# Four fused layers on eight cores: work of s5, graph attention, ssm and ff2 placed on other engines, both batches' key products in one, all orders new

### What does this kernel compute?

```python
# x: (16, 256, 256); every layer takes x and the condition, and gives the next x
# layer 0: s5 (a linear state space scan over the tokens), then a gated MLP "ff0" (256 -> 1024 -> 256)
xs = associative_scan(a * b + u)                 # s5, 64 complex states
x = x + gate_a * (2 * (xs @ Cc).real + D_diag * u)
x = x + gate_ff * (gelu(h @ W1 + b1) @ W2 + b2)
# layer 1: graph attention "gat", twice (d = 0, 1), keys are the first 20 tokens
self_feat = vcq @ W_self.T + b_self
qh = self_feat @ Wq[d].T + bq[d]                 # 16 heads of 16
kh = self_feat[:, :20] @ Wk[d].T + bk[d]
w = softmax(qh . kh / 4 + label_bias)            # over 20 keys, for each head
output += einsum(w, kv, Wout[d]) + bout[d]
x = x + relu(output)
# layer 2: gated MLPs "ssm" (256 -> 256 -> 256) and "ff2" (256 -> 512 -> 256), each on a layer norm
# layer 3: attention "att", then MLP "ff3" (256 -> 1024 -> 256)
```

### What does the change do?

- s5: the two wave tables and their sum go from VectorE to GpSimd, into a buffer of their own; the four normalised rows go from VectorE (subtract, multiply) to ScalarE (scale and bias, with a new small product -mean/std on VectorE); the states, the gated product and the residual go by tile, not by batch, and of batch 1 the states and the residual are made by GpSimd.
- gat: the key products of both batches are one set of products of 40 columns (`hT[:, :, k, 0:NONGT]`), after both batches' `gat_self`; the bias is added to all keys in one operation (`gat_keys`), and GpSimd applies the head mask, one operation for a batch (before: four for a batch on VectorE). The remainder of self_feat, the low key copies and the shift by the maximum go from VectorE to GpSimd; the high key copies and the second query bias go to ScalarE.
- ssm and ff2: ScalarE applies the gelu once, into a buffer in SBUF (`gt`) and not back into the bank; VectorE rounds it by a copy, then subtracts. The bank is free for the next use when the gelu has read it.
- GpSimd takes the remainder of each weight piece in two halves, with waits that place some of them.
- The products of zeros stand one by one at other places; the loads, and all five engines' lists, have a new order.

The diff, cut to its core:

```diff
@@ GpSimd
-            def piece_lo(i, after=None):
+            def piece_lo(i, h, after=None):
                 pool.wait_ge(w_hi_ready, i + 1)
                 if after is not None:
                     pool.wait_ge(*after)
-                pool.tensor_tensor(piece(w_lo, i), w_ring[:, i % RING, 0:PIECES[i][2]], piece(w_hi, i),
+                half = slice(h * PIECES[i][2] // 2, (h + 1) * PIECES[i][2] // 2)
+                pool.tensor_tensor(piece(w_lo, i)[:, half], w_ring[:, i % RING, half], piece(w_hi, i)[:, half],
                                    ALU.subtract).then_inc(w_lo_ready, 1)
...
+            def gat_sf_lo(b):
+                pool.wait_ge(ga["sf_hi"], b + 1)
+                pool.tensor_tensor(h_lo[:, b, :, :], hT[:, b, :, :], h_hi[:, b, :, :], ALU.subtract)\
+                    .then_inc(ga["sf_lo"], 1)
...
+            def gat_KB(b):
+                pool.wait_ge(ga["keys"], b + 1)
...
+                pool.tensor_tensor(KB[b][:, :, :, :], keys[:, b, :, :].unsqueeze(2).broadcast_to([P, 4, HPK, NONGT]),
+                                   head_mask[:, :, :].unsqueeze(1).broadcast_to([P, 4, HPK, NONGT]), ALU.mult)\
+                    .then_inc(ga["KB"], 1)
+
+            def gat_shift(b, t):
+                i = T * b + t
+                pool.wait_ge(ga["smax"], i + 1)
+                s = sco[b][t]
+                pool.tensor_tensor(s[:, :, :], s[:, :, :],
+                                   smax[:, i, :].unsqueeze(2).broadcast_to([P, 2 * HEADS, NONGT]), ALU.subtract)\
+                    .then_inc(ga["s_shifted"], 1)
...
+            gat_sf_lo(0)
+            piece_lo(8, 0, after=(x_ready["ff0"], 3))
+            piece_lo(8, 1)
+            piece_lo(9, 0)
+            gat_kv_lo(0)
+            gat_sf_lo(1)
+            gat_KB(0)
+            gat_KB(1)
+            gat_kv_lo(1)
+            piece_lo(9, 1)
+            gat_shift(0, 0)
+            piece_lo(10, 0)
+            gat_shift(0, 1)
             gat_weigh(0, 0)
+            piece_lo(10, 1, after=(s5["z_ready"], 1))
+            gat_shift(1, 0)
             gat_weigh(0, 1)
+            gat_shift(1, 1)
             gat_weigh(1, 0)
             gat_weigh(1, 1)
@@ ScalarE
+            def s5_rows(i):
+                act.wait_ge(neg_mean_ready, i // T + 1)
+                act.activation(xn[:, i, :], X[:, i, :], ACT.Identity, bias=neg_mean[:, i:i + 1], scale=rstd[:, i:i + 1])\
+                   .then_inc(xn_ready, 1)
...
                 for i in range(2):
-                    act.activation(bank[:, i * NTOK:(i + 1) * NTOK], bank[:, i * NTOK:(i + 1) * NTOK], MLPS[n][1],
+                    to = gt[:, u % HBANKS, i, :] if n in ("ssm", "ff2") else bank[:, i * NTOK:(i + 1) * NTOK]
+                    act.activation(to, bank[:, i * NTOK:(i + 1) * NTOK], MLPS[n][1],
                                    bias=col(f"{n}_b1", 2 * j + i)).then_inc(g_ready, 1)
@@ TensorE
-            def gat_k(b):
-                pe.wait_ge(ga["sfT"], b + 1)
+            def gat_k():
+                pe.wait_ge(ga["sfT"], B)
...
-                        group(OUT[b][:, 256 + g * NONGT:256 + (g + 1) * NONGT],
-                              [(w_gat_k[:, k, d * D + m * P:d * D + (m + 1) * P], hT[:, b, k, 0:NONGT])
+                        group(OUT[0][:, 256 + g * B * NONGT:256 + (g + 1) * B * NONGT],
+                              [(w_gat_k[:, k, d * D + m * P:d * D + (m + 1) * P], hT[:, :, k, 0:NONGT])
                                for k in range(K)], ga["k_psum"] if g == 3 else None)
@@ VectorE
+            def hidden_round(n, b, j):
+                u = use(n, b, j)
+                for i in range(2):
+                    dve.wait_ge(g_ready, 2 * u + i + 1)
+                    dve.tensor_copy(g_hi[b][:, 2 * j + i, :], gt[:, u % HBANKS, i, :]).then_inc(g_round_ready[u % HBANKS], 1)
...
-            def gat_KB(b):
-
-                dve.wait_ge(ga["k_psum"], b + 1)
-                for g in range(4):
-                    stt(KB[b][:, g, :, :],
-                        OUT[b][:, 256 + g * NONGT:256 + (g + 1) * NONGT].unsqueeze(1).broadcast_to([P, HPK, NONGT]),
-                        col("bk", g), head_mask[:, :, :], ALU.add, ALU.mult).then_inc(ga["KB"], 1)
...
+            def gat_keys():
+
+                dve.wait_ge(ga["k_psum"], 1)
+                a = COLS["bk"][0]
+                made = OUT[0][:, 256:256 + 4 * B * NONGT].rearrange("p (g b m) -> p b g m", g=4, b=B)
+                dve.tensor_tensor(keys[:, :, :, :], made, cols[:, a:a + 4].unsqueeze(1).unsqueeze(3)
+                                  .broadcast_to([P, B, 4, NONGT]), ALU.add).then_inc(ga["keys"], B)
@@ SyncE, the loads
             load(cols[:, :], A["cols"], L["small"])
+            load(X[:, T:NT, :], A["x"][1], L["x1"])
             load(X[:, 0:T, :], A["x"][0], L["x0"])
-            load(X[:, T:NT, :], A["x"][1], L["x1"])
             load(wmod_a[:, :, :], A["wmod_a"], L["wmod_a"])
+            load_piece(0)
             load(s5_b[:, :, :, :], A["s5_b"], L["s5_b"])
-            load_piece(0)
             load(wmod_r[:, :, :], A["wmod_r"], L["wmod_r"])
...
```

More of the change, by code:

```diff
@@ L156, in build_program @@
         w_gat_k = sb("w_gat_k", [P, K, 2 * D])
+        keys = sb("keys", [P, B, 4, NONGT])
         w_qpart = sb("w_qpart", [P, K, D])
@@ L307, in build_program @@
         g_ready, g_hi_ready = sem("g_ready"), sem("g_hi_ready")
+        g_round_ready = [sem(f"g_round_ready_{i}") for i in range(HBANKS)]
         hid_psum = [sem(f"hid_psum_{i}") for i in range(HBANKS)]
@@ L354, in tile_steps, with wait_g_hi @@
             return sum(1 + 2 * BANKS[e] for e in names[:names.index(n) + 1])
+        rounded = use("ssm", 0), use("ff3", 0)
+        def wait_g_hi(eng, u, n):
+            first, end = rounded
+            if first <= u < end:
+                eng.wait_ge(g_round_ready[u % HBANKS], 2 * ((u - first) // HBANKS) + n)
+            else:
+                eng.wait_ge(g_hi_ready, 2 * (u if u < first else u - end + first) + n)
         def wait_hidden(eng, u):
@@ L511, in _ @@
             inv_stds("ssm", 0)
-            piece_lo(12, after=(xn_ready, 10))
+            piece_lo(11, 0, after=(xn_ready, 10))
+            piece_lo(11, 1)
+            piece_lo(12, 0)
             inv_stds("ssm", 1)
-            piece_lo(13, after=(xn_ready, 11))
+            piece_lo(12, 1, after=(x_ready["ssm"], 2))
             inv_stds("ff2", 0)
+            piece_lo(13, 0)
             inv_stds("ff2", 1)
@@ L518, in _ @@
             inv_stds("att", 1)
+            piece_lo(13, 1, after=(xn_ready, 19))
             inv_stds("ff3", 0)
-            piece_lo(14)
+            piece_lo(14, 0, after=(h_lo_ready, 18))
+            piece_lo(14, 1, after=(x_ready["s5"], 2))
             inv_stds("ff3", 1)
@@ L649, in gat_self_hi, with gat_kv_hi, gat_q1 @@
                 act.activation(h_hi[:, b, :, :], hT[:, b, :, :], ACT.Copy).then_inc(ga["sf_hi"], 1)
+            def gat_kv_hi(b):
+                act.wait_ge(ga["sf_hi"], b + 1)
+                act.activation(kv_hi[b][:, :, :, :],
+                               h_hi[:, b, :, 0:NONGT].unsqueeze(2).broadcast_to([P, K, HPC, NONGT]), ACT.Copy)\
+                    .then_inc(ga["kv_hi"], 1)
+            def gat_q1(b):
+                act.wait_ge(ga["q_psum"], 2 * b + 2)
+                for k in range(K):
+                    act.activation(QT[b][:, 1, k, :], XT[b][:, k * NTOK:(k + 1) * NTOK], ACT.Identity,
+                                   bias=col("bq", K + k)).then_inc(ga["q1_ready"], 1)
             def gat_q0(b):
@@ L1503, in _ @@
+            up("ff2", 1, 1, "hi", 0)
+            up("ff2", 1, 1, "h_lo", 0)
+            down_bias("ff2", 1, 1)
+            up("ff2", 1, 0, "w_lo", 1)
+            still("ff2", 0)
+            up("ff2", 1, 1, "hi", 1)
+            up("ff2", 1, 0, "h_lo", 1)
+            up("ff2", 1, 0, "hi", 1)
+            up("ff2", 1, 1, "w_lo", 1)
+            up("ff2", 1, 1, "h_lo", 1)
+            up("ff2", 1, 0, "h_lo", 0, last=True)
+            up("ff2", 1, 1, "w_lo", 0, last=True)
             transposes("att", 0)
@@ L1832, in input_lo @@
                                   h_hi[:, b, :, :].rearrange("p k n -> p (k n)"), ALU.subtract).then_inc(h_lo_ready, K)
+            def hidden_round(n, b, j):
+                u = use(n, b, j)
+                for i in range(2):
+                    dve.wait_ge(g_ready, 2 * u + i + 1)
+                    dve.tensor_copy(g_hi[b][:, 2 * j + i, :], gt[:, u % HBANKS, i, :]).then_inc(g_round_ready[u % HBANKS], 1)
             def hidden_lo(n, b, j):
                 u = use(n, b, j)
-                dve.wait_ge(g_hi_ready, 2 * (u + 1))
+                wait_g_hi(dve, u, 2)
                 dve.wait_ge(g_ready, 2 * (u + 1))
-                dve.tensor_tensor(g_lo[b][:, 2 * j:2 * j + 2, :].rearrange("p m n -> p (m n)"), PS[2 + u % HBANKS][:, :],
+                full = PS[2 + u % HBANKS][:, :]
+                if n in ("ssm", "ff2"):
+                    full = gt[:, u % HBANKS, :, :].rearrange("p m n -> p (m n)")
```

(9 more changed lines are left out.)

850 lines of the change are left out of this document (427 added, 423 removed).

### What did one profiled run look like?

How to read it: one execution, slowest core, us unless ns; L and a number is a source line. 1 busy time by engine, 2 the same in 40 slices (tenths; PEclk the granted TensorE clock), 3 DMA queues, 4 the chain that set the end, 5 groups by cost and what they waited for, 6 DMA issues and landing times.

```text
span 167.5 us, 3300 instructions; the slowest of 8 cores (166.4 to 167.5 us)
## 1 busy us (share of the span) xinstructions
PE 153.6 (92%) x1165; PEld 136.4 (81%) x1169; DVE 118.3 (71%) x312; ACT 106.6 (64%) x226; POOL 52.9 (32%) x48
## 2 busy tenths in 40 slices
PE   6659999799999999998998999999799899999992
PEld 2226697578998999996997897999689788999992
DVE  1899478585856979799997558858776677733152
ACT  3444467676967946647284785896659539983840
POOL 8022500895460051963825571010110011600000
PEclk9995999999999999999999999999999999999999
DMA  3999999998008505428000000000000000000012
GB/s 94 281 318 296 320 298 301 311 293 241 16 0 196 184 0 156 131 94 244 7 4 0 0 4 0 0 2 4 0 2 0 0 4 0 0 4 0 0 37 92
DMA packets 4815, 16.48 MB, mean 98 GB/s; under 512 B 544, under 2 KB 1184, under 8 KB 4416
## 3 DMA queue, kind: packets, MB, share of 16 engines
q1 hardware_dynamic: 4800, 16.27, 31.9%
HBM read 15.74 MB, written 0.52 MB: 97 GB/s over the span
## 4 chain that ended last, share of the span: by engine, by line
PE 67%; DVE 24%; issue 3%; POOL 2%; DMA 2%; ACT 1%; DVEq 0%
PE bank L1064 19%; PE bank L1030 19%; PE bank L858 6%; PE bank L879 4%; PE bank L861 3%; PE bank L893 3%; PE bank L970 2%; PE bank L843 2%; DVE stats L1797 2%; DVE gat_sco L1989 2%; DVE gat_sco L2004 2%; DVE ssum L2011 2%; PE bank L1201 2%; DMA cols<-in_cols 2%; DVE smax L1998 1%
## 5 line engine op out<-in xcount | busy, mean ns | idle before, releaser
L473 POOL TENSOR_TENSOR w_lo_ff<-w_ring,w_hi_ff 128x1024 fp32r<-128x1024 f32 x10 | 24.2, 2434 | 15.5 <-ACT w_hi_ff L571 13.3
L480 POOL TENSOR_TENSOR rstd<-var_eps,half_neg 128x2 f32<-128x2 f32 x12 | 9.0, 752 | 55.3 <-DVE var_eps L1630 29.3
L625 ACT ACTIVATE g_hi<-bank,cols 128x256 fp32r<-128x256 f32 x44 | 18.4, 479 | 11.4 <-PE bank L1030 11.4
L1064 PE MATMUL bank<-w_hi_ff,g_hi 128*128 128x256 f32 x80 | 21.2, 292 | 0.0
L1064 PE MATMUL bank<-w_lo_ff,g_hi 128*128 128x256 f32 x80 | 20.4, 283 | 0.0
L1838 DVE TENSOR_TENSOR g_lo<-bank,g_hi 128x512 fp32r<-128x512 f32 x22 | 14.9, 687 | 4.6 <-ACT bank L633 4.5
L633 ACT ACTIVATE bank<-bank,cols 128x256 f32<-128x256 f32 x44 | 17.9, 461 | 0.0
L1064 PEld LDWEIGHTS bank<-w_hi_ff,g_hi 128*128 128x128 f32 x80 | 15.2, 189 | 0.4
L1030 PE MATMUL bank<-h_hi,w_hi_ff 128*128 128x256 f32 x80 | 14.5, 285 | 0.9 <-ACT h_hi L610 0.7
L1064 PEld LDWEIGHTS bank<-w_lo_ff,g_hi 128*128 128x128 f32 x80 | 15.2, 190 | 0.0
L1030 PE MATMUL bank<-h_hi,w_lo_ff 128*128 128x256 f32 x80 | 14.9, 281 | 0.0
(11 more groups left out here) (244 smaller groups left out, 399.9 us busy)
## 6 DMA issues: line engine op xcount, KB each, us to landing
w_ring<-in_piece SPq DMA_DIRECT2D x14, 512.0 KB, 6.1
wmod_r<-in_wmod_r SPq DMA_DIRECT2D x1, 1536.0 KB, 11.9
wmod<-in_wmod SPq DMA_DIRECT2D x1, 1536.0 KB, 12.9
wmod<-in_wmod SPq DMA_DIRECT2D x1, 1024.0 KB, 9.3
adj<-in_adj SPq DMA_DIRECT2D x2, 440.0 KB, 14.9
X<-in_x SPq DMA_DIRECT2D x2, 256.0 KB, 3.9
wmod_a<-in_wmod_a SPq DMA_DIRECT2D x1, 512.0 KB, 6.0
w_gat_k<-in_w_gat_k SPq DMA_DIRECT2D x1, 512.0 KB, 14.9
```

The source lines that it names most:

```text
L473: pool.tensor_tensor(piece(w_lo, i), w_ring[:, i % RING, 0:PIECES[i][2]], piece(w_hi, i), ALU.subtract).then_inc(w_lo_ready, 1)
L480: pool.tensor_tensor(rstd[:, own], var_eps[:, own], half_neg[:, :], ALU.pow).then_inc(rstd_ready, 1)
L625: act.activation(g_hi[b][:, 2 * j + i, :], bank[:, i * NTOK:(i + 1) * NTOK], MLPS[n][1], bias=col(f"{n}_b1", 2 * j + i)).then_inc(g_hi_rea ...
L1064: mm = pe.matmul(out_of(n, T * b + t), g[b][:, m, t * P:(t + 1) * P], w2(w, n, m), start=False, skip_group_check=True, stop=(last and m == ...
```

### How fast was the old version?

| what | before |
|---|---|
| median of three runs | 168.81 us (168.76 to 169.55) |
| profiled execution: its own time, and its span | 169.4 us, 167.5 us |
| cores, span | 166.4 to 167.5 us |
| PE matmuls, weight loads | 153.6 us (92%), 136.4 us (81%) |
| DVE, ACT, POOL | 118.3, 106.6, 52.9 us |
| chain that ended last, by engine | PE 67%, DVE 24%, issue 3%, POOL 2%, DMA 2% |

### What was expected?

In graph attention the chain runs through VectorE, but TensorE, nearly as busy, bounds the gain. Gains of 1.5 (keys), 1.3 (gaps), 0.8 (gelu) and 0.5 (start), less 0.5 for worse fits, make 3.6 us: 165.2 us, range 162.3 to 168.6.

### Did it help?

The kernel now needs 0.59% more time.

The changed kernel took 170.01 us (median of 11 runs, 169.77 to 170.97) against 168.8 us before (11 runs): ratio 1.0059, with a 95% interval of 1.0039 to 1.008. It is slower by about 1 us, or 0.6%; the forecast was 165.2 us, faster. The profiled execution took 169.88 us with a span of 168.2 us; its cores span 167.5 to 168.2 us (before: 166.4 to 167.5).

The account below looks back on a forecast made before the run.

Parts of the forecast that it names:

- the joint key products: Graph attention: both batches' key products in one set save one set of sixteen instructions (1.79 us), counted as 1.5 us.
- TensorE's gaps in attention: Graph attention: emptying VectorE returns only TensorE's gaps, about 1.3 to 2.5 us; 1.3 us was counted.
- the gelu once in ssm and ff2: ssm and ff2: one gelu evaluation instead of two, with rounding on VectorE, gains 0.8 us over both layers.
- tables and rows off VectorE at the start: Start: tables and rows leaving VectorE are worth perhaps 0.5 us, as DMA is 0.97 busy from 20 to 30 us.
- worse fits of the new orders: Whole kernel: a deduction of 0.5 us from the summed gains for worse fits in the new orders.
- The step that failed: Graph attention: 6.3 us and more of work leaves VectorE, so TensorE's gaps there close, 1.3 us counted.
- the first rounded half: ssm and ff2: rounding on VectorE brings this half about 0.3 us later, the remainder about 0.5 us sooner.
- Its measure of the room: ssm and ff2: weight loads leave 1.8 us free from 120 to 130 us, of which 0.8 us was counted.
- The way named for slower: Graph attention waits for GpSimd's queue, grows by 5 us, and the time is 170.5 us; chance of slower 0.14.

### Why was the forecast wrong?

It said faster, 165.2 us, by four gains: the joint key products (1.5 us), TensorE's gaps in attention closed as VectorE is relieved (1.3), the gelu once in ssm and ff2 (0.8), tables and rows off VectorE at the start (0.5), less 0.5 for worse fits of the new orders. The kernel took 170.01 us against 168.8, ratio 1.0059 (1.0039 to 1.008). On the median core the start took 1.2 us more, ff0 and graph attention together 1.6 us less, and everything from ssm on 1.7 us more (v's bias row, 1.0 us of products, moved from ssm into attention and is counted out here). So the joint keys came true; the start, the gaps in attention and the late part failed.

**Main cause: the start got slower, not faster.** Counted was -0.5 us. On the median core ff0's first product came at 32.03 us instead of 30.80, +1.23. With the start put back as before on all engines, and all else as changed, the kernel took 169.33 us, 0.7 us less, a ratio of 1.0024 (0.9999 to 1.005), not told apart from before. On the median core that gave back 0.9 of the 1.3 us by which the last product was late. No other stretch gave back as much when it was put back: with the lists of TensorE, ScalarE and VectorE from ssm on as before, the kernel took 169.82 us, 0.2 us less.

The traces of core 3 show where in the start. The chain before:

```profile
9.49 0.04 DVE var_eps L1630
...
15.03 1.97 PE bank L970 x8
...
27.53 0.17 DVE var_eps L1630
```

and after:

```profile
12.04 0.18 DVE var_eps L1764
...
15.55 2.04 PE bank L1095 x8
...
28.78 0.17 DVE var_eps L1764
```

The first variance waits behind VectorE's rotation tables (12.04 instead of 9.49 us), so s5's first product is 0.5 us later; ff0's variance is 1.25 us later. The engine that was relieved did its remaining work in a worse order. And one more delay was made by the work that left: core 3's timeline has a residual of VectorE beside the states that GpSimd now makes.

```profile
26.12 0.40 DVE L1994 TENSOR_TENSOR X<-X,upd 128x256 f32<-128x256 f32 x1
26.28 1.51 POOL L543 TENSOR_TENSOR s_zz<-s_zst,s_wave 128x256 f32<-128x256 f32 x2 [0.63 <-DVE s_zst L2014]
...
27.10 0.97 DVE L1994 TENSOR_TENSOR X<-X,upd 128x256 f32<-128x256 f32 x1
```

The same operation took 0.40 us and then 0.97 us. These two readings are of the traces; apart, they weren't undone cleanly. With the first variance ahead of the tables, the median core gained 0.84 us at the end, but the time stayed at 170.0 us, as the cores' starts then spread by 1.4 us and the slowest core sets it. With batch 1's states and residual back on VectorE it got 4.9 us slower, by another overlap: GpSimd's weight remainders then ran beside VectorE's rows, two of which took 2.63 us instead of 0.73.

A third part of the start is TensorE's own list. The kernel before opens with fourteen products of zeros, and TensorE was at the upper of its two clock levels by 7.1 us on every core, though on four of them it fell again for a while; the changed kernel opens with four, and there single products of zeros take 0.63 us, the length at the lower level, until 11.8 to 14.5 us. On three cores (0, 2 and 4) the first normalised row was ready 0.3 to 0.6 us before TensorE had done its zeros; on the other five the transpositions followed the row at once. When the first variance came early, the zeros held the slowest core: its rows were ready at 13.36 us and the transpositions began at 14.49. Which share of the loss each of the three has isn't shown, as the run with the start as before put all of them back.

The Trainium skill, page "SBUF — State Buffer", section "SBUF: two separate sides", says that VectorE and GpSimd share one pair of ports, held for a whole instruction by whichever starts first while the other blocks, when VectorE runs in a two-port mode, or has two inputs in SBUF and GpSimd's operation reads SBUF. The stretched operations agree with that: the residual of 0.97 us ended 0.3 us after the GpSimd operation beside it.

**The gaps in attention: 1.3 us counted, none closed.** VectorE's busy time from 70 to 90 us fell from 19.4 to 13.7 us. But TensorE's waits in graph attention were 1.5 us and became 1.8. The one for the queries' copy (0.8 us) went; one for a small tile that VectorE makes of the second batch's input (`nz`, 0.7) and two for GpSimd (0.2 each) came, and the one for the weighing on GpSimd (0.7) stayed. The step that failed is that idle time of TensorE would close as VectorE's total work falls: what counts is the operation that TensorE waits for at each gap. The first scores came 4.5 us later: 1.2 us of that is the late start, and with keys by batch they came 1.3 us sooner; the rest is the new order.

**The joint keys: 1.5 us counted, and the gain came.** The one set took 1.73 us, where a set of 1.79 us had stood for each batch, so 1.8 us of products went, and ff0 and attention together are 1.6 us shorter for the same work. The stage alone hides it (34.37 us instead of 33.47), as v's bias row (1.0 us) and ten products of ff0 (1.2 us) moved into it. With keys by batch the last product of the median core came 2.5 us later (1.3 us of it a wait made by that order).

**The gelu once: 0.8 us counted, and from ssm on it took 1.7 us more.** The single gelu itself is worth more than counted under the new lists: two gelus put back took 172.16 us, 2.2 us slower. But with the old lists and two gelus from ssm on, the kernel took 169.82 us. So with two gelus in both, the new late lists cost 2.3 us (172.16 against 169.82), and they lose what the gelu wins. The trace shows the loss as waits of TensorE, 4.9 us from ssm on where 3.1 had been: for VectorE's normalised rows 3.3 us, where it had waited 0.2. In the old lists the single gelu alone took 180.5 us, +11.7. The forecast said the first rounded half would be 0.3 us later; moving the rounding first in VectorE's list made it 0.5 us slower, so its place was not the loss. Its measure of the room was misread, too: it took weight loads from 120 to 130 us, which on that core is attention (first product at 119.7 us); in ssm and ff2, 94 to 119 us, matmuls were busy 24.1 of 25 us and weight loads 22.2. With the old lists back, 1.3 us of the 1.7 remained from ssm on (70.9 us with v's bias row gone, 70.55 with it before), which stays open.

**The 0.5 us for worse fits was the badly sized term.** The new lists from ssm on alone cost 2.3 us, by the two runs with two gelus, and the start 1.2 us where 0.5 was to be won. In attention the shifts on GpSimd are worth 3.2 us under the new lists, by the run that undid them, and yet no more than the keys' gain is left; there it is the balance of the stage and not a run that says so.

**The way named for slower was the wrong one too.** It was GpSimd as attention's queue, 170.5 us (its own sum, 5 us on 165.2, gives 170.2). That the time is near is chance. The chain of waits after does run 8.8 us through GpSimd; but with the shifts back on VectorE the kernel took 173.25 us, 3.2 us slower, as VectorE then was busy 14.6 of 15 us from 75 us on. GpSimd's queue was the better of two.

**What isn't settled.** The start explains 0.7 of the 1.2 us in time. With it put back the last product of the median core is still 0.5 us late: ff0 then takes 0.4 us longer, ff0 and attention gain by the keys, and the part from ssm on loses. How these would come out one by one wasn't run.

### What carries over to other kernels?

Here, moving work off a busy engine paid only where what stayed got nearer to the one who waits: look at what stands ahead of the first normalisation, the first key, the first score in the new list, and at what ends each wait of TensorE, not at busy sums. Test a long chain through one engine by moving the work back before calling it the cause: here the chain named GpSimd, and undoing it cost 3.2 us. With tuned lists each part alone can lose (11.7 us for one gelu) and each part undone can lose too (2.2 us for the gelu, 3.2 for the shifts, 4.9 for the states), so neither tells what the whole is worth; putting back a whole stretch of lists, on all engines or nearly, told more. And compare stages by the same work: a few products that cross a border hid the keys' gain.

### What did the hardware show that was not expected?

- In these cases an operation of VectorE that met a long one of GpSimd ended only after it, by 0.1 to 0.7 us: a remainder of 512 columns with both inputs in SBUF took 2.75 us beside a GpSimd subtraction of 2.81 us, and 0.69 us from a bank, or from SBUF with nothing beside it; two rows of 256 columns 2.63 us instead of 0.73; one shift of 640 columns 1.78 us instead of 0.82. Moving an input from a bank to SBUF can thus cost more than the operation, where the two engines meet.
- A core's clock can fall after TensorE stood partly still, and one core is enough to set the time. With the start as before, core 2's granted clock was 0.54 and 0.61 from 32 to 36 us, after 1.14 of 2 us busy, and its span was 168.6 us beside 166.9. With keys by batch core 5 fell to 0.50 from 75 to 80 us, and spanned 173.2 us beside about 170.3. These are stretches mostly or wholly at the lower of the two levels, 1.2 GHz. The seven other cores of each execution were busy just as long in the stretch before and stayed at 1.00, so the gap alone doesn't decide it. The Trainium skill, page "TensorE: Matmul & The Clock Gate", section "HAM oscillation — how this bites in real kernels", describes gaps in TensorE's work that throttle it again; the traces agree in kind.
- Sixteen product instructions of 40 columns took 1.73 us and sixteen of 20 columns 1.79 us: at this width a product's columns cost nothing that shows.
- The same eleven products of zeros ended 1.4 us apart on two cores of one execution (7 took 3.17 us and 4 took 1.76 on the one, 2.62 and 1.03 on the other), as single ones had the length of the lower clock level until 14.2 us on the one and 11.3 on the other; so a gain on the median core of 0.84 us left the time where it was. A product of zeros took 0.63 us at the lower level and 0.38 at the upper.
